# Attention's value products over two ring slots at once, with six slots for the turned probabilities

## The edit

The products of two steps are put into one instruction. In tiles 0 and 1 one product reads two neighbouring ring slots, 256 columns; in tile 2 it reads two times 64 columns that lie in two slots. A pair has 6 blocks of products in place of 12: after the transposes of steps 3, 5, 7, 9 and 12, and of step 0 of the next pair. For tile 2 the odd steps go to a second buffer `pT_odd` of two slots, so the ring has six slots in all, and the waits before a slot is written follow the new order.

```diff
--- before.py
+++ after.py
@@ -1390,8 +1390,8 @@
     QW = TP + R
     FULL = 2 * FH // HB
     NS_F = FULL + FH // 2
-    NV = NT * FH // HB
-    NVT = NV // NT
+    NVT = 2
+    NV = NT * NVT
 
     qs_odd = sb("q_stack_odd", [P, FH, QW], F32R)
     yn = sb("y_normed", [P, 2, FH, FD])
@@ -1426,7 +1426,8 @@
     wv_hi = sb("wfv_high", [P, KC, D], F32R)
     wv_lo = sb("wfv_low", [P, KC, D], F32R)
     yT = sb("y_heads_t", [P, FH // HB, P])
-    sb("gap_y", [P, 1536])
+    pT_odd = sb("probs_t_odd", [P, 2, HB, P])
+    sb("gap_y", [P, 512])
 
     wk_hi = sb("wfk_high", [P, KC, D], F32R)
     wk_lo = sb("wfk_low", [P, KC, D], F32R)
@@ -1535,14 +1536,24 @@
     def keys_of(n):
         return P if n < FULL else T
 
-    def values_after(n):
-
-        return n + 1 if n < FULL else FULL + (n - FULL) // 2 + 1
-
-    def covered(g):
+    def slot_of(n):
+
+        if n < FULL:
+            return pT[:, n % 4]
+        k = n - FULL
+        return pT_odd[:, k // 2 % 2] if k % 2 else pT[:, k // 2]
+
+    def freed(g):
 
         i, n = divmod(g, NS_F)
-        return NV * i + values_after(n)
+        if n < 4:
+            return y_sum.at(i - 1, 5 + n // 2)
+        if n < FULL:
+            return y_sum.at(i, n // 2 - 1)
+        k = n - FULL
+        if k % 2:
+            return y_sum.at(i - 1, 6) if k < 4 else y_sum.at(i, 5)
+        return y_sum.at(i, 3 + k // 4)
 
     def pt_signal(g):
 
@@ -1696,8 +1707,8 @@
         def pt_evac(g):
             act.wait_ge(pt_sum.sem, pt_sum.at(0, g + 1))
 
-            act.wait_ge(y_sum.sem, y_sum.at(0, covered(g - 4)))
-            nc.scalar.activation(pT[:, g % 4, 0:3].rearrange("p h n -> p (h n)"), psum[:, PTB[g % 2], 0:3 * P], ACT.Copy
+            act.wait_ge(y_sum.sem, freed(g))
+            nc.scalar.activation(slot_of(g % NS_F)[:, 0:3].rearrange("p h n -> p (h n)"), psum[:, PTB[g % 2], 0:3 * P], ACT.Copy
                                  ).then_inc(pt_out_a.sem, 1)
 
         def y_evac(i, t):
@@ -1864,9 +1875,8 @@
         def pt_evac(g):
             dve.wait_ge(pt_sum.sem, pt_sum.at(0, g + 1))
 
-            if g >= 4:
-                dve.wait_ge(y_sum.sem, y_sum.at(0, covered(g - 4)))
-            V.tensor_copy(pT[:, g % 4].rearrange("p h n -> p (h n)"), psum[:, PTB[g % 2], :]).then_inc(pt_out_d.sem, 1)
+            dve.wait_ge(y_sum.sem, freed(g))
+            V.tensor_copy(slot_of(g % NS_F).rearrange("p h n -> p (h n)"), psum[:, PTB[g % 2], :]).then_inc(pt_out_d.sem, 1)
 
         def normalise(i, t):
             dve.wait_ge(y_norm.sem, y_norm.at(i, t))
@@ -2113,29 +2123,30 @@
 
         def values(i, j):
 
-            t, cc = divmod(j, NVT)
-            if cc == 0:
+            t, half = divmod(j, NVT)
+            if half == 0:
                 pe.wait_ge(yt_out.sem, yt_out.at(i, t))
             if j == 0:
                 pe.wait_ge(v_ready.sem, v_ready.at(i, 1))
             if j == 2 * NVT:
                 pe.wait_ge(v_swapped.sem, v_swapped.at(i, 1))
-            g = NS_F * i + (j if t < 2 else FULL + 2 * cc)
-            out, done = pt_signal(g if t < 2 else g + 1)
+            out, done = pt_signal(NS_F * i + (2 * j + 1 if t < 2 else FULL + 4 * half + 3))
             pe.wait_ge(out.sem, done)
-            y = lambda h: psum[h * FD:(h + 1) * FD, YTB, cc * P:(cc + 1) * P]
+            y = lambda h: psum[h * FD:(h + 1) * FD, YTB, 2 * P * half:2 * P * (half + 1)].rearrange("p (x n) -> p x n", x=2)
+            two = slice(2 * half, 2 * half + 2)
             if t < 2:
                 for h in range(HB):
-                    last = mm(y(h), vx[:, i % 2, t], pT[:, g % 4, h], start=True, stop=True)
+                    last = mm(y(h), vx[:, i % 2, t], pT[:, two, h], start=True, stop=True)
             else:
+                p = lambda h: pT_odd if h // 2 else pT[:, two]
                 for b in range(2):
                     c = slice(b * R, (b + 1) * R)
                     for h in range(HB):
-                        mm(y(h)[:, c], vx[:, i % 2, b], pT[:, (g + h // 2) % 4, 2 * (h % 2), c], start=True, stop=False)
+                        mm(y(h)[:, :, c], vx[:, i % 2, b], p(h)[:, :, 2 * (h % 2), c], start=True, stop=False)
                     for h in range(HB):
                         r = slice(R * (h % 2), R * (h % 2) + R)
                         tail = vx[r, i % 2, 2] if h % 2 == b else vs[r, i % 2]
-                        last = mm(y(h)[:, c], tail, pT[r, (g + h // 2) % 4, 1, c], start=False, stop=True)
+                        last = mm(y(h)[:, :, c], tail, p(h)[r, :, 1, c], start=False, stop=True)
             last.then_inc(y_sum.sem, 1)
 
         def y_rows(i, t):
@@ -2226,10 +2237,10 @@
             p_transposes(g)
             if n == 0 and back:
                 values(i - 1, NV - 1)
-            if 2 <= n < 10:
-                values(i, n - 2)
-            if n in (10, 12, 14):
-                values(i, n // 2 + 3)
+            if n in (3, 5, 7, 9):
+                values(i, n // 2 - 1)
+            if n == 12:
+                values(i, 2 * NVT)
             if n == 15 and beyond:
                 logits(i + 2)
```

## The computation

```python
    def _L0_ffn_ref(x, W_gate, W_qkv):
        ...
        k_shared = jnp.einsum('bth,bthd->btd', indicator, k)
        v_shared = jnp.einsum('bth,bthd->btd', gating_top1, v)
        q = q.reshape(Bb, Tt, H, hd).transpose(0, 2, 1, 3)
        att = jnp.einsum('bhqd,bkd->bhqk', q, k_shared) * (1.0 / math.sqrt(hd))
        causal = jnp.tril(jnp.ones((Tt, Tt), dtype=bool))
        att = jnp.where(causal[None, None, :, :], att, -jnp.inf)
        att = jax.nn.softmax(att, axis=-1)
        y = jnp.einsum('bhqk,bkd->bhqd', att, v_shared)
        ...
```

## Where the time went without the edit

| What | Value |
| --- | --- |
| time, median of 3 runs | 1304.86 us |
| profiled execution, its own time | 1305.04 us |
| span of the profiled execution | 1303.3 us |
| PE busy over the span | 1208.9 us (93%), 8176 matmul records |
| weight loads (PEld) busy | 991.1 us (76%) |
| DVE, ACT, POOL busy | 723.5, 563.5, 520.1 us |
| mean granted TensorE clock | 0.991 |
| line 2129 (tiles 0 and 1), 128 columns | 512 records of 285 ns median |
| line 2134 (tile 2), 64 columns | 512 records of 231 ns median |
| line 2138 (tile 2), 64 columns | 512 records of 228 ns median |

### Profiler output for the unedited kernel

One profiled execution on the slowest core, in us unless ns is written; L12 is line 12 of the kernel. 1 busy time (PEld: TensorE's weight loads), 2 busy tenths in 40 slices (PEclk: granted clock), 3 DMA queues, 4 the chain that ended last, 5 costly groups with the idle time before them and its releaser, 6 DMA issues. The chain is left out here.

```text
span 1303.3 us, 22737 instructions
## 1 busy us (share of the span) xinstructions
PE 1208.9 (93%) x8176; PEld 991.1 (76%) x8176; DVE 723.5 (56%) x1360; ACT 563.5 (43%) x1777; POOL 520.1 (40%) x722
## 2 busy tenths in 40 slices
PE   0389999999999999789999999998999999999997
PEld 0368888888888888567778777787788787887875
DVE  7686655675765533265554545444564555645544
ACT  3344334444433421443433332324546455465556
POOL 2757667666766741143323333211312213122121
PEclk9999999999999999989999999998999999999999
DMA  4132222322222224985666645152443707336051
GB/s 157 61 127 98 105 105 93 118 89 113 106 96 115 90 97 158 307 226 158 198 172 202 194 139 145 50 119 54 88 94 70 161 12 154 82 83 138 10 130 34
DMA packets 63359, 154.78 MB, mean 119 GB/s; under 512 B 9616, under 2 KB 26128, under 8 KB 61712
## 3 DMA queue, kind: packets, MB, share of 16 engines
q1 hardware_dynamic: 63248, 153.33, 40.1%
HBM read 67.19 MB, written 56.62 MB: 95 GB/s over the span
## 5 line engine op out<-in xcount | busy, mean ns | idle before, releaser
L1692 ACT ACTIVATE probs<-psum,row_max 128x128 f32<-128x128 f32 (+1 forms) x384 | 143.0, 387 | 45.9 <-DVE row_max L1861 33.2
L1010 ACT ACTIVATE square_scratch<-psum 128x128 f32<-128x128 f32 x192 | 50.8, 275 | 173.9 <-PE psum L1244 173.9
L1861 DVE TENSOR_REDUCE row_max<-psum 128x2 f32<-128x384 f32 (+1 forms) x128 | 79.2, 619 | 71.8 <-PE psum L2098 42.1
L1992 POOL TENSOR_TENSOR h_rows<-h_rows,y_normed 128x512 f32<-128x512 f32 x24 | 30.7, 1281 | 213.7 <-DVE y_normed L1878 213.7
L1969 POOL TENSOR_TENSOR picked_rows<-picked_rows 128x768 f32<-128x768 f32 (+1 forms) x64 | 61.2, 957 | 104.3 <-DVE picked_rows L1843 100.5
L1184 POOL TENSOR_TENSOR rr<-ss,consts_r 128x3 f32<-128x3 f32 x64 | 13.4, 209 | 197.0 <-ACT square_scratch L1010 194.0
L712 PE MATMUL psum<-m,basis 128*128 128x64 f32 x384 | 48.9, 284 | 43.3 <-POOL basis L664 43.3
L683 POOL TENSOR_TENSOR stage<-stage 128x512 f32<-128x512 f32 x48 | 81.6, 1720 | 14.5 <-DVE stage L565 14.5
L1869 DVE COPY raw_f<-psum 128x512 f32<-128x512 f32 x64 | 44.2, 691 | 76.7 <-PE psum L2111 76.6
L712 PEld LDWEIGHTS psum<-m,basis 128*128 128x128 f32 x384 | 49.6, 203 | 45.3 <-issue 43.3
L1266 PE MATMUL psum<-wo_high,y_high 128*128 128x512 f32 x192 | 79.4, 414 | 1.8 <-issue 1.8
(11 more groups left out here) (272 smaller groups left out, 3527.3 us busy)
## 6 DMA issues: line engine op xcount, KB each, us to landing
qk<-stage SPq DMA_DIRECT2D x24, 512.0 KB, 2.6
v<-stage SPq DMA_DIRECT2D x24, 512.0 KB, 2.6
g<-gate_rows SPq DMA_DIRECT2D x24, 512.0 KB, 2.7
qk_rows<-qk SPq DMA_DIRECT2D x16, 512.0 KB, 7.4
q_stack_even<-q_t_high SPq DMA_DIRECT2D x32, 224.0 KB, 4.8
q_stack_even<-q_t_low SPq DMA_DIRECT2D x32, 224.0 KB, 6.6
q_stack_odd<-q_t_high SPq DMA_DIRECT2D x32, 224.0 KB, 5.1
q_stack_odd<-q_t_low SPq DMA_DIRECT2D x32, 224.0 KB, 6.7
```

The lines of the kernel that those rows point to most:

```text
L1010: last = nc.scalar.activation(sqs[:, h % 2, t], psum[:, OB[h % 2], t * RV:(t + 1) * RV], ACT.Square, accum_out=ss[:, h % 2, t:t + 1])
L1692: last = nc.scalar.activation(pr[:, g % 2, c], psum[:, SB[g % 3], c], ACT.Exp, bias=mx[:, g % 3, x:x + 1], accum_out=dsum[:, t, h:h + 1])
L1861: V.reduce_max(mx[:, g % 3, 0:nh], psum[:, SB[g % 3], 0:nh * w].rearrange("p (h n) -> p h n", h=nh), AX, negate=True).then_inc(s_max.sem, 1)
L1992: G.tensor_tensor(h, h, yn[:, (NT * i + t) % 2].rearrange("p h f -> p (h f)"), ALU.add).then_inc(added.sem, 1)
```

## A guess before measuring

PE was taken to bound the attention stage. Saving 13.6 us on products and 2 us on block entries, less 3 us for waits and the last stretch, gave 12.6 us less: 1292.3 us, between 1286.5 and 1299.5 us.

## Measured

The edit saved 1.4% of the run time.

| | before | after |
| --- | --- | --- |
| time, median | 1304.81 us (4 runs, 1304.07 to 1305.59) | 1286.54 us (4 runs, 1285.82 to 1287.16) |
| span of the profiled execution | 1303.3 us | 1285.3 us |
| PE records | 8176 | 7408 |
| busy PE, PEld | 1208.9, 991.1 us | 1190.9, 978.3 us |

The ratio is 0.9862, 95% interval 0.9846 to 0.9877: 18.3 us faster. The profiled execution lost 18.0 us of its span.

The account below looks back on a forecast made before the run.

Parts of the forecast that it names:

- PE sets the pace, so its time comes off the end: Attention stage: PE is busy 49.82 of 50.00 us, so time it no longer spends shortens the run if others keep up.
- A group of four products has a fixed part of 0.14 us besides its columns, so half as many groups save 13.6 us: Value products, all tiles: half as many at equal columns save 1.7 us a pair, 13.6 us in 8 pairs.
- Going into a block costs something too, at most 5 us in all, taken as 2 us: Transposes before value products: 0.53 against 0.43 us; six entries fewer save up to 0.6 us a pair.
- Some 3 us are given back to waits and in the last stretch: Shorter steps may make PE wait, and the less busy last stretch wastes part of the saving; 3 us off for both.
- the low halves of the queries: Steps without products: being shorter, they may make PE wait for these; no separate size, within the 3 us taken off.
- The other side, that each shortened step waits for ACT's exponentials: Six shortened steps a pair: 0.4 us lost in each of 48, 19 us against 14, giving 1310 us; slower 0.03.

## Review

### Why the prediction came out as it did

The time was within the range, but only just: 18.3 us were gained and 12.6 us forecast, and 1286.54 us lies 0.04 us inside the fast bound of 1286.5 us, while its four runs differ by 1.3 us. The products came out as forecast, and one further term was taken much too low.

The attention stage works in 8 pairs of sequences with 16 steps each; a block is the group of value products that PE runs after a step, and tile 2 is the last third of the queries, whose products have 128 x 32 and 64 x 32 weights in turn. The main cause of the gain is that PE turns half as often into value products, out of them, and between their two shapes of weights: 36 turns a pair before, 18 after. The 12 of these 18 that lay between the shapes or on the way out cost 0.136 us each, 13.1 us in 8 pairs. The 6 on the way in cost 0.09 or 0.17 us each, 6.5 us. That the products are half as many is worth next to nothing by itself. Joint blocks with every product in its old size took 1287.85 us against 1286.54 us, and their products 42.5 us of PE's time against 41.8 us, from 55.3 us before the change. Taking two turns out of each tile-2 block shortened it by 0.272 us, and putting four in lengthened it by 0.543 us with the same instructions.

Point by point:

- **PE sets the pace, so its time comes off the end.** Right. From 1000 to 1050 us PE was busy for 49.79 us after, too, and the span fell by the 18.0 us that PE lost.
- **A group of four products has a fixed part of 0.14 us besides its columns, so half as many groups save 13.6 us.** The size was right: the products took 13.5 us less, and a group of 256 columns 0.57 us where 0.58 us had been extrapolated. The reason was wrong. The two distances that it was read from (0.25 us at 64 columns, 0.36 us at 128) were both of groups with a turn behind them. Where a group of the same shape followed, it started 0.13 us after the last, at 64 columns. The change halved groups and turns together, so the wrong reason gave the right number, by luck. It forecast about 1300 us, 12 us too much, for the single products in joint blocks, and nothing for sorting the tile-2 groups by shape, which took 4.4 us off the products.
- **Going into a block costs something too, at most 5 us in all, taken as 2 us.** This is the term that was mis-sized. It was read from one kind of place, 0.10 us of the transposes in front of a block. In half of the places two-head scores follow now, and there it is 0.17 us: three transposes took 0.42 us in front of products and take 0.25 us in front of those scores. Three places a pair at 0.095 us and three at 0.174 us make 6.5 us in 8 pairs, where 2 us had been taken of a possible 5. That the way in is the same thing as a turn inside a block is likely but not shown by itself: its price was not one price, and only the mean of the two, 0.135 us, is that of the others. With the joint products in tiles 0 and 1 alone, 32 blocks fewer, the transposes took 4.2 us less.
- **Some 3 us are given back to waits and in the last stretch.** A little low: it was 2.8 us before the gate logits and 1.5 us in the last pair. The gate logits came to wait, 0.46 us in each of six pairs, 2.8 us (0.6 us of which comes back within them), because the block after step 14 that had covered DVE's work was gone; with a block put there again the distance before the logits was 0.28 us and the span 3.1 us shorter. The prediction had named the low halves of the queries; PE's waits for those went from 1.2 us to none in the list, and the wait came at the low halves of the inputs instead. The last pair, from its first transposes to its last, took 24.2 us against 25.1 us, 0.9 us less where a full pair had 2.5 us less (52.3 against 54.8 us); PE's waits for probabilities, all in that pair, rose by 1.5 us.
- **The sum.** 13.5 us from the products and 6.5 us from the ways in, less 2.8 us and 1.5 us, is 15.7 us. The scores, logits and projections took 2.3 us less, which makes 18.0 us, the fall of the span. Two differences of 0.4 us cancel in this: the transposes took 2.6 us less and not the 2.2 us that these terms give, and behind the start of PE's last group 0.4 us were lost. Neither was traced.
- **The other side, that each shortened step waits for ACT's exponentials.** It did not come to pass: all of PE's waits for probabilities before its transposes were 1.8 us in 128 steps.

On turns the Trainium skill has a rule, in TensorEngine Tiling (Array Packing), Key Properties: "Changing tiling mode (not just tile) drains the TensorE". The traces agree. The four products of a group, which write different groups of 32 partitions, start 0.01 us apart, groups of the same shape follow each other without a gap, and a change between 128 x 32 and 64 x 32 opens a gap, also where the next group does not need the last one's result. They show the gap and not what PE does in it. The page gives no price; here it was 0.136 us a turn.

### What to carry to other kernels

Before a fixed cost is put on an instruction, look at what stood next to the one that was measured: the distance between starts charges it with the step to its neighbour. Where PE runs small products side by side, sort them by the shape of their weights, and count the turns into them, out of them and between their shapes rather than the instructions; each was about 0.14 us here. Sorting needs no wider operands: with the tile-2 groups sorted, the products took 37.4 us of PE's time against 41.8 us. The gate logits, small weights that do not run side by side, paid next to nothing (below). When a block of work is moved off a place, ask which engine was catching up behind it there.

### What the runs showed of the hardware

- A turn between value products with 128 x 32 and with 64 x 32 weights cost 0.136 us, the same whether two were taken out (0.272 us) or four put in (0.543 us). It did not depend on whether the next group adds to the last one's result: in the changed kernel the first sequence's 64-row groups, which add to what came just before, start 0.356 us behind it, and the second sequence's 128-row groups, which do not, 0.353 us (medians).
- At a turn the weight load is not ahead of the products. The timeline of weight loads (PEld) in the changed kernel, the first loads of three groups:

```profile
1047.67 0.11 PEld L2145 LDWEIGHTS psum<-raw_f,v_shared 128*32 128x32 f32 x2 [0.17 <-issue]
...
1048.02 0.10 PEld L2149 LDWEIGHTS psum<-raw_f,v_shared 64*32 64x32 f32 x1 [0.20 <-issue]
...
1048.37 0.11 PEld L2145 LDWEIGHTS psum<-raw_f,v_shared 128*32 128x32 f32 x2 [0.20 <-issue]
```

They start together with the products (1047.67, 1048.02, 1048.38 us), after 0.17 to 0.20 us in which no weights are loaded. New weights in the same shape show no such gap: with the groups sorted by shape, the loads for the second sequence's products begin at 1048.03 us, 0.11 us ahead of these products (1048.14 us), while those of the first still run.
- The shape of the weights alone is not what costs. The gate logits have 128 x 32 and 128 x 16 weights, and write one after another into the first partitions of their bank. The timeline of PE before, three transposes and the first logits:

```profile
1105.31 0.51 PE L2111 MATMUL psum<-ident,probs 128*128 128x128 f32 x3
1105.58 0.42 PE L2035 MATMUL psum<-x_high,wgate_split 128*32 128x384 f32 x1
1105.84 0.34 PE L2037 MATMUL psum<-x_low,wgate_split 128*16 128x384 f32 x1
```

Transposes and first logits take 0.52 us (1105.31 to 1105.84). Three transposes at 0.11 us and one step between later logits, 0.17 us, make 0.50 us, so the way in costs some 0.02 us. The steps between 128 x 32 and 128 x 16 weights are as long as those between query projections with 128 x 128 weights (0.17 to 0.18 us, at 384 columns each), and the way out to the mask takes 0.17 to 0.19 us. So the turn was paid by the products that run four at a time into four groups of 32 partitions, and not by these; whether that is what makes the difference was not tested.
- Halving the number of products at equal columns and turns changed a block of 64 records by 0.02 us, and one of 16 by 0.005 us (medians 1.437 to 1.417 us and 0.574 to 0.569 us).
